# A four-layer graph network on one core: loads in 4 KB runs, a second column panel turned in place, and three small edits

## The chip, the cores and the metric

The kernel runs on one core of one Trainium2 chip. The metric is the device time of one execution in microseconds, the median of several runs. Times inside an execution come from a profile of one of them.

## The reference

Four layers run one after the other on `x` (4096 x 64) and one matrix `adj` (4096 x 4096, float32, about 1 entry in 256 not zero, the diagonal set). Each adds its result to `x` and normalizes the rows:

```python
x = _layernorm(x + L0(x, adj))   # two hops: x = tanh(concat(adj @ x, x) @ W[k])
x = _layernorm(x + L1(x, adj))   # z = dinv * (x @ W); relu(dinv * (adj.T @ z + z) + b)
x = _layernorm(x + L2(x, adj))   # terms x, adj @ x, 2 adj @ t1 - x, 2 adj @ t2 - t1, each times its weight
x = _layernorm(x + L3(x, adj))   # 8 attention heads, masked with -1e10 * (1 - adj), relu
```

`dinv` is the inverse root of the column sums of `adj` plus one. So `adj` is multiplied five times as it is (two hops, three Chebyshev terms) and once transposed (the second layer), each time with 64 columns, and each product needs the whole result of the one before.

## The kernel before

**Squares.** `adj` is cut into 8 x 8 squares of 512 x 512, 1 MB each. On TensorE the 64-wide vectors are the stationary operand and a square streams past, so a product with `adj` needs the square turned, and the product with its transpose needs it as it lies in DRAM. A square is turned by 16 transposes through PSUM, copied by ScalarE into one of four tile slots, and may be stored turned in `turned_scratch`, from where later stages load it.

**Stages.** HOP1 loads and turns all 64 squares; a square below the diagonal serves both hops at once (`is_fused`). HOP2 does the squares on and above the diagonal: those that HOP1 stored turned ("early") are loaded from `turned_scratch`, the 12 others ("again") are loaded from `adj`, turned, stored, and held for PULL. PULL multiplies the squares on and above the diagonal, as they lie, with `z` (the second layer); each row of PULL stands some squares behind that row's end in HOP2. COLUMN does the same for the squares below the diagonal, which serve as whole column panels. The rows of the second layer are then projected (`pulled_rows`), normalized on VectorE (`norm_pulled`) and give `y2`. BELOW multiplies the turned squares below the diagonal with `y2` as it becomes ready, panel by panel, which is a part of the first Chebyshev term done ahead. CHEB1, CHEB2 and CHEB3 are the three terms; each 512-row panel of them needs the one before. The tail computes features, scores and, for these inputs, a gather of one neighbour's features per row by 32 indirect DMAs, and four last norms.

**Order.** `sequence()` writes down one order of all products, and from it come all counts that semaphores wait for. TensorE, ScalarE and VectorE each go through their own list in program order, so an instruction that waits holds up what stands behind it. SP issues all loads from one queue in the order of their first use (`LOAD_LIST`); `places()` gives each load the slot that becomes free first, of 10 ring slots, and from COLUMN on of all 14, the four tile slots among them. `await_slot` lets SP wait until the last user of the load that held the slot before is done. ScalarE issues the stores, POOL the indirect loads, which wait for the last `y2`.

**Turned in place.** In COLUMN panel 0, seven squares stay in their slots after the product with `z`; `swap` turns each by 16 transposes into four PSUM banks and ScalarE copies them back over the square (L1202), so that BELOW of panel 0 needs no load. A swap waits for the copies of the swap before it. The products of BELOW are at L801, PULL at L821, COLUMN at L833, projections at L857, swaps at L938, transposes of HOP1 and HOP2 at L749, products of HOP2, CHEB at L776 and L779, the scan for the largest entries of each square (VectorE) at L1313.

**The tail.** `feats_of` (L1026) writes the features of a panel into the bank `pe_rows`, and `next_rows` lets it wait until what the bank held before has been read. VectorE reads them at L1636 and L1637, in its order behind the norm of the panel before. `inverse_root` is a seed by two integer instructions (L1275, L1276) and three Newton steps.

Of the kernel before, what the change touches and what calls it, by code (L numbers as in the profile page):

```python
# [7 lines left out]
I32 = mybir.dt.int32  # L8
# [38 lines left out]
S_H1, S_H2, S_GCN, S_ONE, S_C3 = range(5)  # L47
# [25 lines left out]

def is_early(i, k):

    return i > 3 or (k - i) % 2 == 0
# [53 lines left out]
def pulls(i):  # L130

    return [(PULL, i, c) for c in range(QUARTERS - 1, i // 2 - 1, -1)]


def column_pulls(k):
    return [(COLUMN, k, r) for r in range(k + 1, PANELS)]
# [11 lines left out]
def sequence():  # L148

    seq = squares(HOP1)  # L150
    for p, square in enumerate(HOP2_LIST):
        seq.append(square)
        for i in hop2_due(p, "pull"):
            seq += pulls(i)
    for i in late_pulls():
        seq += pulls(i)
    seq += column_pulls(6) + column_pulls(5) + column_pulls(4) + pulls(ROW_ORDER[HOP2][-1])
    seq += column_pulls(3) + column_pulls(2) + column_pulls(1) + belows(6) + belows(5) + belows(4)
    seq += column_pulls(0) + belows(3) + belows(2) + belows(1) + belows(0)
    return seq + squares(CHEB1) + squares(CHEB2) + CHEB3_LIST  # L160
# [12 lines left out]
def last_scan(load):  # L173

    if len(load) == 4:
        return max(SCAN_NO[HOP1, load[1], k] for k in (2 * load[2], 2 * load[2] + 1))
# [3 lines left out]
def is_paired(stage, i, k):  # L180

    return stage == HOP1 and (i > 0 or k > 1)


def loads_of(item):
# [3 lines left out]
    if is_paired(*item):  # L189
        return [(HOP1, i, c // 2, half) for half in range(2)]  # L190
    if stage == PULL:
        return [(HOP2 if is_again(i, k) else PULL, i, k) for k in pair(i, c)]
    if stage == BELOW:
        return [(BELOW, i, r) if i else (COLUMN, i, r) for r in pair(i + 1, c)]
    return [item]

# [116 lines left out]
def bank_order():  # L313
# [13 lines left out]
    rows += [("pulled", k) for k in range(PANELS - 1, -1, -1)]  # L327
# [35 lines left out]
def build(nc, x, adj, w_hop, w_gcn, b_gcn, w_cheb, w_gat, att_self, att_neigh, b_gat, out):  # L363
    ctx = ExitStack()
    with ctx:
# [29 lines left out]
        stack = sb("stack", [P, 5, F])  # L395
# [149 lines left out]
        def lying(square, m):  # L545

            if not is_paired(*square):
                return slot_of(SLOT[square])[:, m, :]
            _, i, k = square
            start = SLOT[HOP1, i, k // 2, m // 2] * TILE + (2 * (m % 2) + k % 2) * PANEL  # L550
# [22 lines left out]
        def unnormed_of(i):  # L573
            return second_hop[:, :, :] if ROW_ORDER[CHEB3].index(i) % 2 else spare[:, 0, :, :]

# [39 lines left out]
        def _(sp):  # L615
# [19 lines left out]
            def load(square):  # L635
# [9 lines left out]
                if stage in (HOP1, PULL) or square in TURN_NO:  # L645
                    source = adj[i * PANEL:(i + 1) * PANEL, k * PANEL:(k + 1) * PANEL]
                elif stage == COLUMN:
                    source = adj[k * PANEL:(k + 1) * PANEL, i * PANEL:(i + 1) * PANEL]
# [79 lines left out]
        def _(pe):  # L728
# [54 lines left out]
            def multiply_below(item):  # L783
# [10 lines left out]
                for b in range(PB):  # L794
                    for r in held:
                        square = (BELOW, k, r) if k else (COLUMN, k, r)
                        have(square)
                        if k == 0 and b == 0:
                            pe.wait_ge(swapped_back, PB * r)
                        lone = len(held) == 1  # L800
                        ins = pe.matmul(bank[side(b if lone else r), :], vectors[:, k * PB + b, 0, :],  # L801
                                        slot_of(SLOT[square])[:, b, :], start=(b <= lone), stop=(b >= PB - 1 - lone))
                ins.then_inc(multiplied, 1)

            def pull_row(i):

                pe.wait_ge(z_ready, ROW_ORDER[HOP2].index(i) + 1)
                for item in pulls(i):
# [7 lines left out]
                    held = loads_of(item)  # L816
                    for m in range(PB):
                        for square in held:
                            have(square)
                            lone = len(held) == 1  # L820
                            ins = pe.matmul(bank[side(m if lone else square[2]), :], z[:, i * PB + m, :],  # L821
                                            slot_of(SLOT[square])[:, m, :], start=(m <= lone), stop=(m >= PB - 1 - lone))
                    ins.then_inc(pulled, 1)

            def pull_column(k):

                pe.wait_ge(evacuated, PB * len(TURN_LIST))
                need(pe, column_taken, PANELS - 2 - k - 1)
                for square in column_pulls(k):
                    r = square[2]  # L830
                    have(square)
                    for m in range(PB):
                        ins = pe.matmul(bank_of(square)[side(m), :], z[:, r * PB + m, :], slot_of(SLOT[square])[:, m, :],  # L833
                                        start=(r == k + 1 and m < 2), stop=(r == PANELS - 1 and m >= 2))
# [73 lines left out]
            def pulled_rows(k):  # L908
                next_rows(("pulled", k))
                if k == PANELS - 1:  # L910
                    pe.wait_ge(sent_taken, len(SENT))
                    project(F, [(pulled_acc[:, k // 2, :], wb[:, W_GCN, F * (k % 2):F * (k % 2) + F])])
                else:
                    pe.wait_ge(pull_joined, PANELS - 1 - k)
                    project(F, [(pulled_sums[:, k % CUTS, :], stack[:, S_GCN, :])])

            def below_rows(k, swaps=()):

                pe.wait_ge(y2_ready, PANELS - k)
                for at, item in enumerate(belows(k)):  # L920
                    multiply_below(item)
                    for r in swaps[at:at + 1]:
                        swap(r)

            def swap(r):

                n, square = r - 1, (COLUMN, 0, r)
                for b in range(PB):
# [4 lines left out]
                    elif b == 2:  # L933
                        pe.wait_ge(column_taken, PANELS - 2)
                    elif b == 3:
                        pe.wait_ge(column_taken, PANELS - 1)
                    for m in range(PB):
                        ins = pe.transpose(swap_bank(b)[:, m * P:(m + 1) * P],  # L938
                                           slot_of(SLOT[square])[:, m, b * P:(b + 1) * P], ident[:, :])
                    ins.then_inc(swapped, 1)  # L940

            pull_column(6)
            pull_column(5)
            pull_column(4)
            pull_row(ROW_ORDER[HOP2][-1])
            pulled_rows(7)
# [796 lines left out]
```

## Time and profile before

| | |
|---|---|
| median of 3 runs | 1043.7 us (1041.61 to 1045.08) |
| the profiled execution | 1043.66 us |
| its span | 1041.8 us |
| TensorE busy | 927.4 us (89%) |
| VectorE, ScalarE busy | 485.1 us (47%), 261.8 us (25%) |
| DMA moved | 375.64 MB, mean 361 GB/s |
| loads from `turned_scratch`, from `adj` | 153 and 128, 1 MB each |
| stores to `turned_scratch` | 64, 1 MB each |

The span is what lies between the first and the last instruction of the profiled execution; all times in the rows are microseconds from its start. PE is TensorE's products and transposes, PEld its weight loads, DVE VectorE, ACT ScalarE, POOL GpSimd, SP the engine that issues the loads.

### The profile page before, as it was taken

What the parts mean: (1) busy time and instruction counts of PE and PEld (TensorE: products, weight loads), DVE (VectorE), ACT (ScalarE), POOL (GpSimd) and SP (SyncE); (2) the same over time, 40 slices, a digit from 0 to 9 for tenths busy, and PEclk for the clock granted to TensorE, in tenths of its full rate; (3) what the DMA queues carried; (4) which work ended last, traced back from release to release, by engine and by line L of the source; (5) the groups of instructions that cost most, each with busy time, mean ns of one, the idle gap of its engine ahead of it and who ended that gap; (6) DMA issues with size and microseconds to landing.
All of it is one profiled execution on the core that took longest, in us unless ns stands there. A gap on an engine that the chain in (4) does not pass through costs nothing.

```text
span 1041.8 us, 11917 instructions
## 1 busy us (share of the span) xinstructions
PE 927.4 (89%) x4290; PEld 457.8 (44%) x4290; DVE 485.1 (47%) x1313; ACT 261.8 (25%) x709; POOL 74.6 (7%) x88
## 2 busy tenths in 40 slices
PE   5999999998999999898788899999999999999600
PEld 4565665665665434333223353444444444334300
DVE  6786856666531535435256433342124211455545
ACT  3676655554544412211000130000000000000000
POOL 4000000000000000000000010111102200000173
PEclk9999999999999999999999999999999999999855
DMA  9999999999999999999999999999989998995012
GB/s 308 398 417 419 420 421 420 422 422 420 423 420 403 375 393 400 408 412 391 387 387 406 409 418 421 421 388 348 349 294 361 368 353 318 372 422 211 17 37 44
DMA packets 99599, 375.64 MB, mean 361 GB/s; under 512 B 19344, under 2 KB 19408, under 8 KB 71760
## 3 DMA queue, kind: packets, MB, share of 16 engines
q1 hardware_dynamic: 86352, 297.81, 73.7%
q10 hardware_dynamic: 9216, 67.11, 15.3%
q0 software_dynamic: 3968, 9.90, 2.9%
q8 instruction: 36, 0.59, 0.2%
q14 instruction: 27, 0.22, 0.1%
HBM read 305.59 MB, written 69.21 MB: 360 GB/s over the span
## 4 chain that ended last, share of the span: by engine, by line
PE 77%; DMA 13%; POOL 3%; DVE 3%; issue 3%; ACT 0%; SPq 0%; POOLq 0%; DVEq 0%; ACTq 0%
PE pe_far L776 28%; PE pe_near L779 18%; DMA arena<-in_adj_dram 13%; PE pe_turn L749 10%; PE pe_rows L857 4%; POOL vectors L722 3%; PE pe_more L749 3%; PE pe_far L779 2%; PE pe_far L821 2%; PE pe_more L821 2%; PE pe_turn L801 2%; PE pe_near L801 2%; PE pe_flip L850 1%; PE pe_rows L1026 1%; PE pe_turn L938 1%
## 5 line engine op out<-in xcount | busy, mean ns | idle before, releaser
L776 PE MATMUL pe_far<-arena,vectors 128*128 128x512 f32 x672 | 296.9, 595 | 0.6 <-DVE vectors L1580 0.5
L779 PE MATMUL pe_near<-arena,vectors 128*64 128x512 f32 x880 | 212.3, 608 | 7.6 <-ACT half_sums L1135 5.0
L776 PEld LDWEIGHTS pe_far<-arena,vectors 128*128 128x128 f32 x672 | 124.9, 191 | 143.3 <-issue 142.3
L1313 DVE MAX8 top<-arena 128x8 f32<-128x512 f32 x256 | 158.3, 681 | 61.7 <-DMA arena<-in_adj_dram 58.4
L1110 ACT ACTIVATE arena<-pe_turn 128x512 f32<-128x512 f32 x240 | 137.1, 595 | 138.2 <-PE pe_turn L749 137.0
L749 PE MATMUL pe_turn<-ident,arena 128*128 128x128 f32 x960 | 124.6, 281 | 16.9 <-issue 9.6
L749 PEld LDWEIGHTS pe_turn<-ident,arena 128*128 128x128 f32 x960 | 109.3, 144 | 59.0 <-issue 47.6
L779 PEld LDWEIGHTS pe_near<-arena,vectors 128*64 128x64 f32 x880 | 56.1, 137 | 111.2 <-issue 84.0
L712 POOL DMA_INDIRECT pulled_sums<-in_adj_dram,cut_no_u x32 | 30.5, 952 | 793.0 <-DVE vectors L1305 586.6
L1567 DVE TENSOR_TENSOR sums<-pe_far,sums 64x512 f32<-64x512 f32 x14 | 9.6, 683 | 150.4 <-PE pe_far L776 150.4
L833 PE MATMUL pe_turn<-arena,vectors 128*64 128x512 f32 x224 | 54.0, 603 | 14.0 <-DMA arena<-in_adj_dram 13.9
L749 PE MATMUL pe_more<-ident,arena 128*128 128x128 f32 x256 | 40.2, 281 | 0.0
L821 PE MATMUL pe_more<-arena,vectors 128*64 128x512 f32 x152 | 38.6, 595 | 1.3 <-DMA arena<-in_adj_dram 1.3
L1110 ACT ACTIVATE arena<-pe_more 128x512 f32<-128x512 f32 x64 | 38.7, 605 | 0.4 <-PE pe_more L749 0.3
L1110 ACT ACTIVATION_READ_ACCUMULATOR arena<-pe_turn 128x1 f32 x192 | 38.7, 202 | 0.1
L821 PE MATMUL pe_far<-arena,vectors 128*64 128x512 f32 x136 | 34.1, 596 | 4.5 <-DMA arena<-in_adj_dram 2.9
L1385 DVE TENSOR_TENSOR sums<-sums,half_sums 64x512 f32<-64x512 f32 x16 | 11.0, 686 | 56.8 <-ACT sums L1137 56.6
L833 PEld LDWEIGHTS pe_turn<-arena,vectors 128*64 128x64 f32 x224 | 14.4, 136 | 49.6 <-DMA arena<-in_adj_dram 29.6
L857 PEld LDWEIGHTS pe_rows<-stack,sums 128*128 128x128 f32 x192 | 23.8, 194 | 22.8 <-issue 22.8
L722 POOL DMA_INDIRECT vectors<-feats_scratch,neighbour_u x32 | 32.7, 1021 | 9.9 <-issue 9.4
L749 PEld LDWEIGHTS pe_more<-ident,arena 128*128 128x128 f32 x256 | 31.5, 146 | 0.0
L857 PE MATMUL pe_rows<-stack,sums 128*128 128x64 f32 x192 | 26.8, 283 | 4.2 <-issue 2.4
(180 smaller groups left out, 679.5 us busy)
## 6 DMA issues: line engine op xcount, KB each, us to landing
arena<-turned_scratch SPq DMA_DIRECT2D x153, 1024.0 KB, 10.2
arena<-in_adj_dram SPq DMA_DIRECT2D x128, 1024.0 KB, 18.3
turned_scratch<-arena ACTq DMA_DIRECT2D x64, 1024.0 KB, 8.4
vectors<-in_x_dram SPq DMA_DIRECT2D x8, 128.0 KB, 14.1
feats_scratch<-below SPq DMA_DIRECT2D x8, 128.0 KB, 3.0
out_dram<-shared SPq DMA_DIRECT2D x4, 256.0 KB, 2.6
pulled_sums<-in_adj_dram,cut_no_u POOLq DMA_INDIRECT x32, 7.9
vectors<-feats_scratch,neighbour_u POOLq DMA_INDIRECT x32, 2.4
```

The costliest lines, as they stand in the source:

```text
L712: pool.indirect_dma_start(cuts[:, b % CUTS, :], None, adj_cuts, bass.IndirectOffsetOnAxis(cut_no_u[:, b:b + 1], 0))\
L722: pool.indirect_dma_start(attended[:, b, :], None, feats_dram[:, :], bass.IndirectOffsetOnAxis(neighbour_u[:, b:b + 1], 0))\
L749: ins = pe.transpose(turn_bank(use)[:, m * P:(m + 1) * P], lying(square, m)[:, b * P:(b + 1) * P], ident[:, :])
L776: ins = pe.matmul(bank[:, :], vectors[:, k * PB + b, slot:slot + 2, :].rearrange("p a f -> p (a f)"), tile, start=(first and b == 0), stop ...
L779: ins = pe.matmul(bank[side(b), :], vectors[:, k * PB + b, slot, :], tile, start=(first and b < 2), stop=(last and b >= 2))
L801: ins = pe.matmul(bank[side(b if lone else r), :], vectors[:, k * PB + b, 0, :], slot_of(SLOT[square])[:, b, :], start=(b <= lone), stop=( ...
L821: ins = pe.matmul(bank[side(m if lone else square[2]), :], z[:, i * PB + m, :], slot_of(SLOT[square])[:, m, :], start=(m <= lone), stop=(m ...
L833: ins = pe.matmul(bank_of(square)[side(m), :], z[:, r * PB + m, :], slot_of(SLOT[square])[:, m, :], start=(r == k + 1 and m < 2), stop=(r ...
L857: ins = pe.matmul(pe_rows[:, b, 0:width], source[:, b * P:(b + 1) * P], w, start=(e == 0), stop=(e == len(terms) - 1))
L1110: act.activation(tile_of(square)[:, b, :], turn_bank(use)[:, :], ACT.Copy, accum_out=total if square[0] == HOP1 else None).then_inc(evacua ...
L1313: ins = dve.max(top8[:, m, :], lying(square, m))
L1385: ins = dve.tensor_tensor(to, to, half_of(stage, i)[half, :], ALU.add)
```

## The change

- **Pairs.** The "again" squares are chosen in whole column pairs (`AGAIN`), and all loads of PULL, COLUMN and the again squares take two squares side by side, in two halves of rows, so that a row of a load is 4 KB of DRAM in one run in place of 2 KB. A pair of PULL on the diagonal of an odd row holds the square left of it too, which leaves COLUMN; COLUMN goes by pairs of column panels, row 7 first. The again squares stay 12.
- **Column panel 1 turned in place.** COLUMN's last pair of panels holds panels 0 and 1, and both are turned in place, 12 swaps in place of 7; BELOW of panel 1 needs no load then, and BELOW of panel 0 needs (0,1) only. All BELOW stands behind all COLUMN. `pulled` rows come in the order 6 to 0, then 7.
- **Four first squares** of HOP1 load singly, where two did.
- **Last features** go to the bank `pe_turn[0]`, and wait only for the reading of their own panel's Chebyshev rows.
- **Root seed**: one instruction in place of two.

Lists and loads:

```diff
+AGAIN = {0: (2, 3), 1: (2, 3), 2: (3,), 3: (3,)}
 def is_early(i, k):
-    return i > 3 or (k - i) % 2 == 0
+    return k // 2 not in AGAIN.get(i, ())
...
-def column_pulls(k):
-    return [(COLUMN, k, r) for r in range(k + 1, PANELS)]
+def column_pulls(c):
+    return [(COLUMN, c, r) for r in range(PANELS - 1, 2 * c + 1, -1)]
...
-    seq += column_pulls(6) + column_pulls(5) + column_pulls(4) + pulls(ROW_ORDER[HOP2][-1])
-    seq += column_pulls(3) + column_pulls(2) + column_pulls(1) + belows(6) + belows(5) + belows(4)
-    seq += column_pulls(0) + belows(3) + belows(2) + belows(1) + belows(0)
+    seq += column_pulls(2) + column_pulls(1)[:-1] + pulls(ROW_ORDER[HOP2][-1]) + column_pulls(1)[-1:]
+    seq += column_pulls(0) + belows(6) + belows(5) + belows(4) + belows(3) + belows(2) + belows(1) + belows(0)
...
 def is_paired(stage, i, k):
-    return stage == HOP1 and (i > 0 or k > 1)
+    return stage == HOP1 and (i > 0 or k > 3) or stage == HOP2 and is_again(i, k)
+def is_swapped(k, r):
+    return k < 2 and r > 1
+SWAPS = [(k, r) for k in (1, 0) for r in range(2, PANELS)]
+Y2_ORDER = (6, 5, 4, 3, 2, 1, 0, 7)
...
     if is_paired(*item):
-        return [(HOP1, i, c // 2, half) for half in range(2)]
+        return halves(HOP1 if stage == HOP1 else PULL, i, c // 2)
     if stage == PULL:
-        return [(HOP2 if is_again(i, k) else PULL, i, k) for k in pair(i, c)]
+        return halves(PULL, i, c)
+    if stage == COLUMN:
+        return halves(COLUMN, c, i)
     if stage == BELOW:
-        return [(BELOW, i, r) if i else (COLUMN, i, r) for r in pair(i + 1, c)]
+        return [load for r in pair(i + 1, c)
+                for load in (halves(COLUMN, r, i // 2) if is_swapped(i, r) else [(BELOW, i, r)])]
+def halves(stage, i, c):
+    return [(stage, i, c, half) for half in range(2)]
```

TensorE:

```diff
 def pull_row(i):
-                    for m in range(PB):
-                        for square in held:
-                            have(square)
+                    for load in loads_of(item):
+                        have(load)
+                    for m in range(PB):
+                        for k in pair(0, item[2]):
...
 def swap(n):
+                k, r = SWAPS[n]
                 for b in range(PB):
                     if n:
                         pe.wait_ge(swapped_back, PB * (n - 1) + b + 1)
...
-            pull_column(6)
-            pull_column(5)
-            pull_column(4)
+            pull_column(column_pulls(2))
+            pull_column(column_pulls(1)[:-1])
             pull_row(ROW_ORDER[HOP2][-1])
-            pulled_rows(7)
-            pull_column(3)
+            pull_column(column_pulls(1)[-1:])
             pulled_rows(6)
-            pull_column(2)
+            pull_column(column_pulls(0)[:1])
             pulled_rows(5)
-            pull_column(1)
+            pull_column(column_pulls(0)[1:3])
             pulled_rows(4)
+            pull_column(column_pulls(0)[3:5])
+            pulled_rows(3)
+            pull_column(column_pulls(0)[5:])
             below_rows(6)
-            pulled_rows(3)
             below_rows(5)
             pulled_rows(2)
             below_rows(4)
-            pull_column(0)
+            swap(0)
             pulled_rows(1)
-            swap(1)
-            below_rows(3, (2, 3))
+            below_rows(3, (1, 2))
             pulled_rows(0)
-            below_rows(2, (4, 5, 6))
-            below_rows(1, (7,))
-            below_rows(0)
+            below_rows(2, (3, 4, 5))
+            pulled_rows(7)
+            below_rows(1, (6, 7, 8))
+            swap(9)
+            below_rows(0, (10, 11))
...
 def feats_of(i):
-                next_rows(("feats", i))
+                if i == ROW_ORDER[CHEB3][-1]:
+                    pe.wait_ge(rows_taken, ROWS_NO["f3", i] + 1)
+                else:
+                    next_rows(("feats", i))
```

VectorE (ScalarE's lists follow the new order of columns and swaps; the columns' sums are joined per pair of panels):

```diff
 def inverse_root(y, v_in, t):
-                link(dve.tensor_scalar(t.bitcast(U32), v_in.bitcast(U32), 1, None, ALU.logical_shift_right))
-                link(dve.tensor_scalar(y.bitcast(I32), t.bitcast(I32), -1.0, float(0x5F3759DF), ALU.mult, ALU.add))
+                link(dve.tensor_scalar(y.bitcast(I32), v_in.bitcast(I32), -0.5, float(0x5F3759DF), ALU.mult, ALU.add))
...
 def raise_diagonal(i):
+                for half, load in enumerate(halves(PULL, i, i // 2)):
+                    dve.wait_ge(loaded[SLOT[load]], 16 * LOADS[load])
...
+            join_pulled(2)
             norm_pulled(6)
             norm_pulled(5)
+            join_pulled(1)
             norm_pulled(4)
             add_below(6)
+            add_below(5)
             norm_pulled(3)
+            add_below(4)
+            join_pulled(0)
             norm_pulled(2)
+            add_below(3)
             norm_pulled(1)
             norm_pulled(0)
+            add_below(2)
+            norm_pulled(7)
+            add_below(1)
+            add_below(0)
```

## Rows read from the trace of the kernel before

**Rows 1.** The page's 40 slices, busy tenths of TensorE and of the DMA.

```profile
PE   5999999998999999898788899999999999999600
...
DMA  9999999999999999999999999999989998995012
```

**Rows 2.** Windows by stage: length, busy of each engine, granted clock, DMA share, GB/s.

```profile
40.00:300.00 260.00, 255.48 (x1423) 158.56 (x1422) 172.56 (x414) 152.94 (x478) 0.00 (x0) 0.99 1.02 421
...
372.00:494.00 122.00, 113.81 (x560) 47.50 (x557) 56.08 (x153) 24.02 (x45) 0.00 (x0) 1.00 1.04 404
494.00:550.00 56.00, 44.54 (x192) 13.87 (x192) 20.80 (x67) 1.79 (x3) 0.00 (x0) 1.00 1.05 388
...
586.00:642.00 56.00, 55.69 (x312) 26.98 (x308) 20.48 (x55) 15.05 (x29) 3.08 (x3) 1.00 1.01 420
642.00:766.00 124.00, 122.59 (x376) 55.54 (x376) 35.13 (x72) 9.46 (x16) 14.15 (x15) 1.00 0.97 375
766.00:890.00 124.00, 121.61 (x361) 53.84 (x362) 33.15 (x73) 5.08 (x9) 13.24 (x14) 1.00 0.90 338
...
250.00:251.00 1.00, 1.00 (x6) 1.00 (x5) 1.00 (x2) 1.00 (x5) 0.00 (x0) 0.50 1.03 422
```

**Rows 3.** Timeline of TensorE: start, length, instruction, idle before and its end.

```profile
487.16 5.70 PE L833 MATMUL pe_turn<-arena,vectors 128*64 128x512 f32 x24
...
585.60 1.94 PE L833 MATMUL pe_turn<-arena,vectors 128*64 128x512 f32 x8 [0.74 <-DMA arena<-in_adj_dram]
...
642.48 1.94 PE L779 MATMUL pe_near<-arena,vectors 128*64 128x512 f32 x8 [0.79 <-DVE below L1492]
```

**Rows 4.** DMA issues between 367.5 and 368; the last column is us to landing.

```profile
arena<-in_adj_dram SPq DMA_DIRECT2D x1, 1024.0 KB, 5.3
```

**Rows 5.** DMA issues between 770 and 779, where the queue runs empty.

```profile
arena<-turned_scratch SPq DMA_DIRECT2D x3, 1024.0 KB, 4.8
```

**Rows 6.** The chain that ended last, 587 to 632: start, length, what.

```profile
587.54 1.04 PE pe_rows L857 x8
...
611.69 3.58 PE pe_near L801 x16
...
617.17 3.58 PE pe_turn L801 x16
...
631.39 3.43 PE pe_turn L801 x16
```

**Rows 7.** Timeline of TensorE around two waits for loads.

```profile
248.52 1.55 PE L749 MATMUL pe_turn<-ident,arena 128*128 128x128 f32 x12 [2.90 <-issue]
...
255.42 1.47 PE L749 MATMUL pe_turn<-ident,arena 128*128 128x128 f32 x12
...
260.60 1.47 PE L749 MATMUL pe_turn<-ident,arena 128*128 128x128 f32 x12
...
504.76 3.65 PE L821 MATMUL pe_far<-arena,vectors 128*64 128x512 f32 x14 [1.57 <-DMA arena<-in_adj_dram]
```

**Rows 8.** Timeline: TensorE's third turn, and VectorE at 248.

```profile
22.07 2.79 PE L749 MATMUL pe_turn<-ident,arena 128*128 128x128 f32 x12 [5.12 <-issue]
...
248.55 2.47 DVE L1313 MAX8 top<-arena 128x8 f32<-128x512 f32 x4 [7.62 <-DMA arena<-in_adj_dram]
```

**Rows 9.** Timeline of all engines in the tail.

```profile
978.54 0.38 ACT L1223 ACTIVATE flipped_y<-pe_flip 128x256 f32<-128x256 f32 x1 [2.90 <-PE pe_flip L1017]
...
979.17 0.17 DVE L1275 TENSOR_SCALAR root_t<-root_x 128x4 uint32<-128x4 uint32 x1
979.38 0.17 DVE L1276 TENSOR_SCALAR spread<-root_t 128x4 int32<-128x4 int32 x1
...
981.69 0.21 DVE L1637 TENSOR_TENSOR att<-pe_rows,spread 128x64 f32<-128x64 f32 x1
981.96 2.00 PE L1026 MATMUL pe_rows<-gat_w,flipped_y 128*128 128x80 f32 x8 [3.46 <-DVE att L1637]
...
983.99 0.42 DVE L1636 TENSOR_TENSOR below<-pe_rows,spread 128x256 f32<-128x256 f32 x1 [2.09 <-PE pe_rows L1026]
```

## The prediction on record

> **What bounds the kernel now.** I read the page's slices first: TensorE is busy nine tenths and the DMA engines are full in nearly every slice until the tail [rows 1], so a share of busy time decides nothing here, and I cut the span by stage [rows 2]. In the first hop (40 to 300) both are full and the DMA moves 421 GB/s. From 372 to 586 TensorE has gaps and the DMA is full at 404 and then 388 GB/s: here loads set the pace. From 586 to 642, the products below the diagonal, TensorE has no gap, and in the two Chebyshev stages after it hardly one. So the change must be judged at two places: when the last column load lands (585.56, the moment at which the waiting product of [rows 3] starts), and how long TensorE takes from there to the first Chebyshev product at 642.48 [rows 3]. That is 56.9 us.
>
> **The loads up to the last column.** One load is 1 MB (1.0486e6 bytes): 2.70 us at 388 GB/s, 2.50 us at 420. I write down both load lists from the code. Before, PULL (0,0) is issued at 367.5 and lands 5.3 us later [rows 4], at 372.8. From there to COLUMN (0,7) the list holds 53 loads from adj and 21 from turned_scratch (six of them for BELOW 6, 5, 4, which stand ahead of column 0), and 6 tiles are stored: 53 x 2.70 + 27 x 2.50 = 210.6 us, against 585.56 - 372.8 = 212.8 measured. The 2.2 left over I keep. After the change the same stretch, from the first half of the pair (0,0) on, has 53 halves in 4 KB runs, 16 turned tiles and 5 stores: the BELOW loads now stand behind all columns, and the sixth store falls before. The price of a 4 KB half: the only stretch that has them is the first hop, 421 GB/s with the stores mixed in, 2.50 us; the other bound is that nothing changes, 2.70. I take 2.50, since it is the same kind of load. Sum: 74 x 2.50 + 2.2 = 187.2, so the last column lands at 560.0, 25.6 us earlier (10.6 of it from the rate, 15.0 from six BELOW loads moved back). Could TensorE hold it up? It started its columns at 487 [rows 3]; with four more squares in the pulls and 11 column pairs, the last row's pull and four projections still ahead that is 487 + 6.9 + 37.7 + 6.9 + 4.2 = 543, so loads still decide. At nothing, because this load-bound stretch covers them: three joins instead of seven on VectorE, two diagonal adds in place of one (8 x 0.7 = 5.6 us if all came to light), the projections by other weights.
>
> The Trainium skill, "DMA: Bandwidth & Descriptors", section Specifications, states that transfers of 512 B or more already run at line rate. By that the longer runs would gain nothing and the sum would be 10.6 us higher; [rows 2] differ, 388 against 421, but the second has stores in it. This is one of the rivals below.
>
> **After the last column: slots.** Here the change gives it all back, and more. The arena has 14 slots. Every half of column panel 0 (six row pairs, two halves each: 12 slots) now holds panels 0 and 1 of the tiles that are turned in place, and its last reader is in below_rows(0), at the very end. The rule that gives a load the slot that is free first leaves two slots, those of COLUMN (1,4), to all 16 BELOW loads, one after the other; before, seven slots were held and seven ran free. SP issues in order, so each load waits for TensorE's last product from its slot, and TensorE waits for the load. The queue is empty then; the nearest row of a load with nothing ahead of it is 4.8 us from issue to landing [rows 5], and a second one issued with it comes 2.5 later, 7.3.
>
> What TensorE can do meanwhile: a pair of squares takes 3.43 us, a lone one half of that, a swap of 16 transposes 1.90 (pair and swap have a pitch of 5.48, less 3.58), a projection 1.05 [rows 6]. In program order the waits are: (5,7) after (6,7), 4.8; (4,5), behind one projection, 3.75; (4,7), 4.8; (3,4) and (3,5), behind a swap and a projection, 7.3 - 2.95 = 4.35; (3,6) and (3,7), behind a swap, 5.4; (2,3), behind swap and projection, 1.85; (2,5), behind a swap, 2.9; (2,6) and (2,7), 5.4. Sum 33.25. After that panels 1 and 0 need no load but (0,1), long there. VectorE does not add: norm_pulled(3) now stands behind add_below(5), which waits for the late product, but below_rows(3) is some 18 us behind that, and a norm (8 instructions of some 0.45 us, 11 of 0.20, as their like in [rows 9]) takes about 6. ScalarE's four copies of a swap are covered by the pair behind it, except at swap 9, which follows swap 8 at once.
>
> **The clock.** After a wait of 2.90 us TensorE's granted clock was 0.50 (1.2 GHz) from 250 to 251, and the stretch from one turn to the next was 6.90 us against 5.18 right after: 1.7 us lost; behind the wait of 1.57 us at 504.76 the stretch's clock is 1.00 [rows 2, 7]. Seven of my eight waits are 2.9 us or longer: 7 x 1.7 = 11.9. Bounds: 0 if none costs anything, and twice as much, since the waits are up to 5.4 us long and the clock may fall before the product starts.
>
> TensorE from the last column's landing to the first Chebyshev product: 3.43 for the last column pair, 28 squares 48.04 (12 pairs, 4 lone), 12 swaps 22.8, 4 projections 4.2, waits 33.25, clock 11.9, the last addition 0.8: 124.4, against 56.9. So +67.5, and the two places together are +41.9.
>
> **Chebyshev stages:** the prefetch is thinner, but four slots come free 8.8 us before the end and four more 3.4 before, so the first fused squares have landed; these stages have DMA to spare (375 and 338 GB/s) [rows 2]. Nothing.
>
> **First squares loaded singly.** The third turn waited until 22.07, 5.12 us [rows 8]. Starting up to 5 us earlier moves work ahead, but the DMA is full from there on, and at 245 TensorE and VectorE (7.6 us) wait for loads [rows 7, 8]; what is won at the start is waited for there. I take 0; bounds -5.0, and +0.4 for two more squares in 2 KB runs (2 x 0.2).
>
> **Tail.** The last features started at 981.96, behind VectorE's reading of the features before them; with their own bank they can start when the flip is copied, at 978.92, and end long before VectorE is free. The last reading then follows L1637 at 981.75 (the shorter seed, one instruction of 0.20, taken off) in place of 983.99: 2.24 us. The final norm behind the gathers saves another 0.20 [rows 9]. The other roots are covered by TensorE. Sum -2.4.
>
> **Total:** 41.9 + 0 - 2.4 = +39.5 us. The profiled execution took 1043.66 us around a span of 1041.8, and the median of the three runs is 1043.7, the same: 1043.7 + 39.5 = 1083.2, forecast 1083.
>
> **Rivals.** *Two slots suffice* (ends on the other side, chance 0.06): the loads for BELOW land inside TensorE's work. Then waits and clock fall away, 39.5 - 33.25 - 11.9 = -5.7, and the time is 1038.0. It decides where waits and clock together cost less than 5.7 us; against it stand 4.8 us for a load alone and eight loads or couples of loads in series. *The run length does nothing* (0.12): the column stretch is slow for another reason than its 2 KB runs, so the last column lands 10.6 later: 1094. This is what the skill's page named above would have; against it, the first hop reads the same tensor at 421 GB/s. *Pairs hold up the front* (0.06): a pull now waits for two halves, a late diagonal for two adds; with the 5.6 us of adds and one load of 2.7 to 5 us the last column lands some 10 later: 1093. It needs loads to stop queueing between 372 and 560, where the profile before shows a full queue. *About no change* (0.03): the two-slot waits overlap by half or more, and the clock stays up: 1044.
>
> **Numbers.** The forecast has the remaining 0.73. Its own range, with clock 0 to 23.8 and the start's 5 us, goes from 1066 to 1095; landing times in a queue with one or two loads are seen for three loads only, and 1 us more or less in eight steps is 8 each way, so I widen to 1058 and 1106, which takes in both slower rivals and leaves the two others and the ends, about 2 in 10. About 0.3% is what a measurement of this kernel can tell from no change. Slower 0.91, same 0.03, faster 0.06.
>
> **What would show it.** Right: the last column product near 560; from there eight waits of TensorE for DMA arena<-turned_scratch at L801's place, 2 to 5.4 us each, 33 in sum; SP waiting for the products of BELOW between its loads, each landing in about 5 us; the granted clock at 0.5 in parts of that stretch; DMA far below 420 GB/s there; the last features before 981 plus the shift. Wrong: TensorE without gaps there, or loads that land in 2 to 3 us; a column pitch still at 5.4 us per pair; the Chebyshev stage starting with waits for loads.

## The result and the profile after

| | before | after |
|---|---|---|
| median of 4 runs | 1043.4 us (1041.6 to 1045.1) | 1092.9 us (1086.2 to 1095.2) |
| ratio | | 1.046 (95% interval 1.041 to 1.051) |
| profiled execution, span | 1043.66, 1041.8 us | 1086.18, 1084.4 us |
| DMA moved | 375.64 MB | 370.41 MB |

The change costs 4.6%, and the page's slices show at once where. TensorE's busy share, its granted clock and what the DMA moved:

```profile
PE   6799999999999999887876679999999999999800
...
PEclk8899999999999999999996989999999999999955
DMA  9999999999999999999983443999998999998022
GB/s 304 400 414 422 419 420 422 423 421 423 423 417 407 373 416 418 415 417 409 409 354 135 179 171 129 376 421 422 412 336 303 376 350 334 335 423 335 14 41 45
```

In [rows 1] the DMA is full or nearly so from the first slice to the tail. Now four slices, 569 to 678 us, run at 129 to 179 GB/s, and TensorE is not full either in three of them. Neither engine is the limit there; something stands between them. The windows by stage (length, busy of PE, PEld, DVE, ACT, POOL, clock, DMA share, GB/s) give its size:

```profile
40.00:300.00 260.00, 260.00 (x1453) 161.37 (x1452) 173.63 (x417) 156.67 (x490) 0.00 (x0) 1.00 1.02 420
...
494.00:561.00 67.00, 52.20 (x246) 20.36 (x245) 24.09 (x82) 1.58 (x3) 0.00 (x0) 1.00 1.03 410
561.00:689.90 128.90, 99.04 (x466) 45.62 (x466) 40.01 (x116) 25.38 (x49) 3.08 (x3) 0.88 0.46 173
689.90:813.90 124.00, 122.71 (x376) 55.52 (x376) 34.97 (x72) 9.46 (x16) 14.17 (x15) 1.00 0.99 401
```

The columns now move 410 GB/s, where [rows 2] have 388. The Chebyshev stages are as they were. All that is lost lies in the 128.9 us between, which were 56.9 before. TensorE's timeline there (start, length, instruction, idle time before and what ended it), first the last two column pairs, then the waits of the products below the diagonal, then the first Chebyshev product:

```profile
555.97 3.65 PE L864 MATMUL pe_turn<-arena,vectors 128*64 128x512 f32 x16 [1.48 <-DMA arena<-in_adj_dram]
...
561.07 3.65 PE L864 MATMUL pe_turn<-arena,vectors 128*64 128x512 f32 x16 [0.41 <-DMA arena<-in_adj_dram]
...
571.23 6.56 PE L829 MATMUL pe_turn<-arena,vectors 128*64 128x512 f32 x14 [3.96 <-DMA arena<-turned_scratch]
...
582.83 3.68 PE L829 MATMUL pe_far<-arena,vectors 128*64 128x512 f32 x8 [2.82 <-DMA arena<-turned_scratch]
...
591.38 5.03 PE L829 MATMUL pe_more<-arena,vectors 128*64 128x512 f32 x14 [3.54 <-DMA arena<-turned_scratch]
...
603.76 3.65 PE L829 MATMUL pe_near<-arena,vectors 128*64 128x512 f32 x14 [1.44 <-DMA arena<-turned_scratch]
...
615.30 5.01 PE L829 MATMUL pe_turn<-arena,vectors 128*64 128x512 f32 x14 [1.84 <-DMA arena<-turned_scratch]
...
626.04 3.68 PE L829 MATMUL pe_near<-arena,vectors 128*64 128x512 f32 x8 [2.99 <-DMA arena<-turned_scratch]
...
645.62 5.21 PE L829 MATMUL pe_near<-arena,vectors 128*64 128x512 f32 x14 [1.47 <-DMA arena<-turned_scratch]
...
689.88 1.94 PE L805 MATMUL pe_near<-arena,vectors 128*64 128x512 f32 x8 [0.80 <-DVE below L1517]
```

Two things are to be seen. Before nearly every product up to 646 us TensorE waits for a load; and behind six of these eleven waits the same instructions take longer: eight matmuls 3.68 us in place of 1.94, fourteen 5.03 in place of 3.65. The granted clock says why: 0.50 (1.2 GHz) in place of 1.00 (2.4 GHz). Three of those stretches and, for comparison, a later one without waits for loads:

```profile
571.00:576.00 5.00, 4.77 (x12) 1.47 (x13) 0.00 (x0) 0.00 (x0) 0.00 (x0) 0.50 0.00 0
583.00:586.00 3.00, 3.00 (x8) 0.88 (x8) 1.07 (x5) 0.00 (x0) 0.00 (x0) 0.50 0.47 199
626.00:629.00 3.00, 2.96 (x8) 0.86 (x8) 2.69 (x8) 0.00 (x0) 0.00 (x0) 0.50 0.33 139
655.00:685.00 30.00, 29.31 (x177) 15.46 (x174) 7.96 (x22) 12.39 (x24) 3.08 (x3) 1.00 0.39 139
```

TensorE's waits from 561 to 690, summed (us in total, times, longest):

```profile
PE pe_near L829 <- DMA arena<-turned_scratch: 10.2, 5, 3.0
PE pe_turn L829 <- DMA arena<-turned_scratch: 9.8, 4, 4.0
PE pe_more L829 <- DMA arena<-turned_scratch: 3.5, 1, 3.5
PE pe_far L829 <- DMA arena<-turned_scratch: 2.8, 1, 2.8
```

The same of SP, which issues the loads, from 555 to 690:

```profile
SPq L679 <- PE pe_near L829: 74.1, 6, 23.0
SPq L679 <- PE pe_turn L829: 37.7, 5, 12.0
```

And the loads issued from 561 to 650, the last column being the median us from issue to landing:

```profile
arena<-turned_scratch SPq DMA_DIRECT2D x13, 1024.0 KB, 4.9
```

TensorE waits 26.3 us for loads, in 11 places, while SP waits for TensorE's products before it may issue the next load, and a load then needs 4.9 us, as those of [rows 5], where the queue runs empty (4.8). The two wait for each other in turn.

### The profile page after: what moved, and what is told of

It reads as the page before. It is cut to its first block, busy times and chain, and to the rows that moved or that the text cites. A ratio compares the mean times of both kernels' runs of the same rounds, so it can differ in the third digit from the quotient of the medians.

```text
span 1084.4 us, 12055 instructions
## 1 busy us (share of the span) xinstructions
PE 944.2 (87%) x4370; PEld 466.5 (43%) x4370; DVE 474.8 (44%) x1283; ACT 269.7 (25%) x725; POOL 73.4 (7%) x88
## 2 busy tenths in 40 slices
DMA packets 83009, 370.41 MB, mean 342 GB/s; under 512 B 19265, under 2 KB 19329, under 8 KB 55809
## 4 chain that ended last, share of the span: by engine, by line
PE 73%; DMA 18%; POOL 3%; DVE 2%; issue 2%; SPq 1%; ACT 0%; POOLq 0%; DVEq 0%; ACTq 0%
PE pe_far L802 27%; PE pe_near L805 17%; DMA arena<-in_adj_dram 12%; PE pe_turn L775 10%; DMA arena<-turned_scratch 5%; PE pe_rows L888 4%; PE pe_turn L829 3%; POOL vectors L748 3%; PE pe_more L775 2%; PE pe_far L805 2%; PE pe_near L829 2%; PE pe_far L848 2%; PE pe_flip L881 1%; PE pe_more L848 1%; SPq L689 1%
## 5 line engine op out<-in xcount | busy, mean ns | idle before, releaser
L805 PE MATMUL pe_near<-arena,vectors 128*64 128x512 f32 x880 | 211.7, 608 | 8.0 <-ACT half_sums L1169 5.0
L864 PE MATMUL pe_turn<-arena,vectors 128*64 128x512 f32 x192 | 43.8, 597 | 11.6 <-DMA arena<-in_adj_dram 11.6
L848 PE MATMUL pe_far<-arena,vectors 128*64 128x512 f32 x160 | 36.3, 595 | 7.0 <-DVE arena L1458 5.5
L829 PE MATMUL pe_turn<-arena,vectors 128*64 128x512 f32 x112 | 32.9, 679 | 9.8 <-DMA arena<-turned_scratch 9.8
L775 PE MATMUL pe_more<-ident,arena 128*128 128x128 f32 x256 | 39.5, 278 | 0.0
L848 PE MATMUL pe_more<-arena,vectors 128*64 128x512 f32 x160 | 36.2, 595 | 3.6 <-DVE arena L1458 3.6
L829 PE MATMUL pe_near<-arena,vectors 128*64 128x512 f32 x88 | 25.8, 680 | 10.2 <-DMA arena<-turned_scratch 10.2
```

Of the source, the lines that this page charges most:

```text
L775: ins = pe.transpose(turn_bank(use)[:, m * P:(m + 1) * P], lying(square, m)[:, b * P:(b + 1) * P], ident[:, :])
L805: ins = pe.matmul(bank[side(b), :], vectors[:, k * PB + b, slot, :], tile, start=(first and b < 2), stop=(last and b >= 2))
L848: ins = pe.matmul(bank[side(k), :], z[:, i * PB + m, :], lying((PULL, i, k), m), start=(m == 0), stop=(m == PB - 1))
L864: ins = pe.matmul(bank_of(item)[side(k), :], z[:, r * PB + m, :], lying((COLUMN, r, k), m), start=(r == PANELS - 1 and m == 0), stop=(r == ...
```

## The experiments

Milestones are those of each kernel's profile: the start of the last column product, and that of the first Chebyshev product. The times are medians; ratios are to the kernel before on the same chip, and kernels measured on different chips are compared by them.

| kernel | us | ratio (interval) | last column | first Chebyshev |
|---|---|---|---|---|
| before | 1043 | 1 | 585.60 | 642.48 |
| after | 1092.9 | 1.046 (1.041 to 1.051) | 561.07 | 689.88 |
| none turned in place | 1035.4 | 0.994 (0.992 to 0.995) | 562.54 | 639.49 |
| two slots more | 1049.6 | 1.006 (1.004 to 1.008) | 563.55 | 653.47 |
| belows ahead | 1071.0 | 1.027 (1.026 to 1.029) | in one group from 571.60 | 673.41 |
| two edges alone | 1040.0 | 0.997 (0.996 to 0.999) | 586.33 | 643.21 |
| four swaps | 1031.8 | 0.990 (0.988 to 0.991) | 562.09 | 635.53 |
| halves of pairs cut, 4 KB | 1038.9 | 0.998 (0.995 to 1.000) | 561.85 | 638.62 |
| halves of pairs cut, 2 KB | 1049.4 | 1.008 (1.005 to 1.010) | 572.27 | 649.01 |
| four early swaps | 1032.1 | 0.992 (0.989 to 0.995) | 564.51 | 635.34 |
| six early swaps | 1036.4 | 0.995 (0.993 to 0.997) | 569.90 | 642.76 |
| sums sooner | 1033.4 | 0.991 (0.989 to 0.993) | 565.63 | 635.81 |

Two more kernels, in which every load is cut in two, took 1278 and 1311 us; they stand under "Run length, first try".

The theory: two slots are left for the loads below the diagonal. The rival: TensorE's own added work, the swaps, sets the stage.

**Two slots more.** Nothing of the change is undone; only the slots for the loads below the diagonal are doubled, in the memory of the buffer `low`, for whose last reader SP then waits once (not shown).

```diff
+MORE = 2
...
-        slots = range(SLOTS if square[0] >= COLUMN else RING)
+        slots = range(SLOTS + MORE if square[0] == BELOW else SLOTS if square[0] >= COLUMN else RING)
...
-        low = sb("low", [P, PANELS, PANEL])
+        low = arena[:, SLOTS * TILE:(SLOTS + MORE) * TILE].rearrange("p (a n) -> p a n", n=PANEL)
```

> All of the change, and two slots more for the loads below the diagonal (in the memory of the buffer low, which lies idle then): four instead of two. If two slots are the cause: a count by hand with 4.85 us from a free slot to a landed square and 2.56 us between landings gives 34 us of waits with two slots and 2 us with four, so the 26 us of waits for these loads fall below 5, the stage of 129 us shrinks to 97 to 106, the clock in it rises, and the time is 1054 to 1064. If TensorE's added work sets the stage, the waits shrink but the swaps' copies or the next step are waited for instead: 1080 to 1092.

The stage falls from 128.8 to 89.9 us, the time by 43. The window of that stage has the clock at 1.00:

```profile
563.50:653.50 90.00, 83.48 (x466) 41.41 (x466) 39.98 (x116) 25.38 (x49) 3.08 (x3) 1.00 0.65 248
```

and of TensorE's waits from 400 to 700 one of 1.1 us is for a load below the diagonal:

```profile
PE pe_near L832 <- DVE below L1520: 1.9, 1, 1.9
PE pe_turn L832 <- DMA arena<-turned_scratch: 1.1, 1, 1.1
```

All 12 swaps are still in it. So of the change's loss of 50 us at the median, 43 hang on two slots. Of the 71.9 us by which the stage had grown, 33 stay: the work that the change moved there or added, the five further swaps (9.5 us at 1.90 each) among it, and some waits for VectorE. The fall is larger than either theory had it (1049.6 against 1054 to 1064, and the stage 89.9 against 97 to 106): with the 25 us of waits for loads all 12 us of the lower clock went too.

**None turned in place**, which frees all twelve slots and loads all 28 squares.

```diff
 def is_swapped(k, r):
-    return k < 2 and r > 1
+    return False
```

> No square of column panels 0 and 1 is turned in place: the twelve swaps go, all 28 squares below the diagonal are loaded singly, and the halves of the columns give up their slots as soon as their column products are done. If the changed kernel's loss is TensorE waiting for loads that have only two slots: from the last column (561 us) the 28 loads run one behind the other at 2.56 us each, 71.7 us, the waits become one long stretch bound by transfers, the first Chebyshev-1 product stands at 633 to 640, and the time is 1028 to 1036. If the loss is TensorE's own added work (twelve swaps, 22.8 us, and the clock), the stage falls by 23 to 30 us from 129 and the time is 1056 to 1064.

The first theory's numbers came: 639.49 and 1035.4. The stage is 77.0 us, 28 loads at 2.56 being 71.7, with the DMA full:

```profile
562.50:639.50 77.00, 62.82 (x274) 22.93 (x274) 39.96 (x116) 0.60 (x1) 3.08 (x3) 0.93 1.01 421
```

Here the limit has passed from the slots to the transfers: TensorE has 62.8 us of work in 77, and its last wait in the stage is for a load. Its longest is for VectorE, though, which stands little behind the transfers as a limit:

```profile
606.80 5.63 PE L829 MATMUL pe_near<-arena,vectors 128*64 128x512 f32 x16 [6.33 <-DVE below L1515]
...
635.06 3.65 PE L829 MATMUL pe_turn<-arena,vectors 128*64 128x512 f32 x14 [1.49 <-DMA arena<-turned_scratch]
```

The change without its second part is 0.6% faster than the kernel before.

**Belows ahead.** The six loads for panels 6, 5 and 4 go back ahead of the last column pair.

```diff
-    seq += column_pulls(0) + belows(6) + belows(5) + belows(4) + belows(3) + belows(2) + belows(1) + belows(0)
+    seq += belows(6) + belows(5) + belows(4) + column_pulls(0) + belows(3) + belows(2) + belows(1) + belows(0)
```

TensorE's list follows it.

> All of the change, but the six single squares of panels 6, 5 and 4 are loaded and multiplied ahead of the last column pair, where the kernel before had them. If two slots are the cause: these six loads then find free slots, the last column square lands about 15 us later (576), and the stage behind it loses six squares (10 us) and the waits of those six loads (about 13 us): first Chebyshev-1 product 8 to 12 us earlier than 690, time 1074 to 1084. If the added work of TensorE is the cause, the stage loses the six squares only while the columns end 15 us later: 1088 to 1100.

The direction is the slots', the size larger than I had it: the first Chebyshev product stands 16.5 us earlier, where 8 to 12 were expected, and 1071.0 lies below both ranges. Two rows of the waits from 400 to 700 carry it, 13.6 us in six places instead of 26.3 in eleven:

```profile
PE pe_turn L829 <- DMA arena<-turned_scratch: 6.8, 3, 3.1
PE pe_near L829 <- DMA arena<-turned_scratch: 6.8, 3, 3.1
```

**Two edges alone**: the kernel before with the edits of its two ends.

```diff
-    return stage == HOP1 and (i > 0 or k > 1)
+    return stage == HOP1 and (i > 0 or k > 3)
```

and the last features' bank and the root seed as in the change.

> The kernel before with the two edits at the ends alone: four first squares singly, the last features into a bank of their own, the shorter root seed. By the prediction's steps the start gives nothing and the tail 2.4 us: 1041. By the trace of the changed kernel, whose first second-hop product stood 2.8 us earlier, the start gives 2.8 us and the tail 2.4 us or more: 1036 to 1039, second-hop product at 313. If neither is on the path that ends last: 1043 to 1044.

1040.0, 2.8 us less (interval 1.5 to 4.3): between the two expectations. In its profile the second hop's first product stands at 315.48, hardly earlier than before (315.86), and what lies behind the first Chebyshev product is 3.6 us shorter. The eleven profiles with four single first squares, the two kernels with all loads cut left aside, have that product anywhere from 312.50 to 315.48, 314.0 in the mean; the kernel before was profiled once. So the start is worth perhaps 2 us, and one profile of the kernel before can't tell that from nothing.

**Four swaps.** If slots and transfers are what matters, there is a best number of swaps: each saves a load of 2.56 us and costs TensorE 2 us and, for each row of squares, two slots.

```diff
 def is_swapped(k, r):
-    return k < 2 and r > 1
+    return k < 2 and r in (2, 3)
```

> The change with four swaps only: of panels 0 and 1 the squares of rows 2 and 3, whose four halves come last, are turned in place; the other eight are loaded (24 loads below the diagonal, ten free slots). If slots and transfers set the stage: behind the last column (562) transfers take 24 times 2.56, 61 us, and TensorE 28 squares, four swaps and four projections, 60 us, both under the 77 us of the kernel with none in place: first Chebyshev-1 product at 627 to 632 and 1024 to 1029. If TensorE's added swaps were the loss, it would come out above the kernel with none in place, 1037 to 1044.

1031.8: faster than with no swap (0.988 to 0.991 against 0.992 to 0.995), so four swaps are a gain and not a loss. It has the lowest median here, though four early swaps and sums sooner, below, can't be told from it. It misses my range by 3 us. The stage is 73.4 us in place of 65 to 70, with waits for VectorE, whose norms of `y2` and sums stand in one order:

```profile
581.85 0.66 PE L968 MATMUL pe_far<-ident,arena 128*128 128x128 f32 x4 [1.22 <-DVE below L1516]
...
607.58 3.65 PE L829 MATMUL pe_near<-arena,vectors 128*64 128x512 f32 x16 [2.38 <-DVE below L1516]
...
635.53 1.94 PE L805 MATMUL pe_near<-arena,vectors 128*64 128x512 f32 x8 [0.79 <-DVE below L1516]
```

**Run length, first try.** All loads are cut in two, the turned squares by partitions (64 and 64).

```diff
-                    sp.dma_start(slot_of(SLOT[square]).rearrange("p m n -> p (m n)"), turned_dram[r, c])\
-                        .then_inc(loaded[SLOT[square]], 16)
+                    for part in range(2):
+                        half = slice(part * P // 2, (part + 1) * P // 2)
+                        sp.dma_start(slot_of(SLOT[square])[half].rearrange("p m n -> p (m n)"), turned_dram[r, c][half])\
+                            .then_inc(loaded[SLOT[square]], 16)
```

> The kernel with none in place, each load of 1 MB cut into two transfers on the same semaphore, runs kept at their length (4 KB for the halves of pairs, 8 KB for turned squares). It is the comparison for the next kernel. If a transfer's number costs nothing beside its bytes: 1033 to 1039. If each further transfer costs something: 288 of them at 0.05 us or more, 1048 and above.

> As the kernel with halved transfers, but the 64 halves of pairs behind the first hop are cut by column, so that their runs are 2 KB again while everything else stays. If run length sets the rate, a pair of the last columns takes 5.40 us instead of 5.12, the last column lands 5 to 9 us later, and the time is 4 to 10 us above the kernel with halved transfers. If run length does nothing (every run here is far over 512 bytes), the pitch stays at 5.12 and the two agree within 2 us.

Both miss by far. The executions of the first range from 1204 to 1357 us, of the second from 1225 to 1358, so nothing on the run length can be read from them. The cut of the turned squares is the likely reason, and the second try, which leaves them whole, bears it out: in the first hop, which loads none of them, the first kernel still moves 415 GB/s; in the Chebyshev stages, which load hardly anything else, 286, with the DMA engines full.

```profile
40.00:300.00 260.00, 256.76 (x1429) 158.92 (x1426) 170.75 (x410) 154.10 (x482) 0.00 (x0) 0.99 1.02 415
...
700.00:900.00 200.00, 166.51 (x497) 65.31 (x498) 49.15 (x107) 9.45 (x16) 17.25 (x18) 0.94 1.02 286
```

**Run length, second try.** Turned squares stay whole; only the halves of pairs are cut, over all 128 partitions, by row blocks (4 KB runs) or by columns (2 KB, shown here), the latter behind the first hop. The base is the kernel with none turned in place.

```diff
+                    for part in range(2):
+                        m, n = slice(part, part + 1), slice(0, two)
+                        if square[0] != HOP1:
+                            m, n = slice(0, 2), slice(part * PANEL, (part + 1) * PANEL)
+                        sp.dma_start(whole[:, m, n], piece[:, m, n]).then_inc(loaded[SLOT[square]], 16)
```

> The kernel with none in place, where only the halves of pairs are cut, into two transfers of 512 KB over all 128 partitions with 4 KB runs; turned squares stay whole. If the cut over 64 partitions each was what slowed the turned squares before: 1033 to 1040, and the pairs of the last columns at 5.12 us as uncut. If a larger number of transfers was what cost: above 1060.

> The same with the 64 halves behind the first hop cut by column, so that their runs are 2 KB. If run length sets the rate: pitch of the last columns 5.3 to 5.5 us in place of 5.12, and 4 to 10 us above the kernel with 4 KB runs. If it does nothing: pitch 5.12 and the same time within 2 us.

The number of transfers costs little, as expected (1038.9 against 1035.4, on another chip), and with whole turned squares the first Chebyshev stage moves 418 GB/s:

```profile
640.00:764.00 124.00, 122.13 (x379) 55.87 (x376) 36.07 (x73) 9.46 (x16) 14.18 (x15) 1.00 1.01 418
```

The run length costs 10.5 us, a little more than the 4 to 10 expected. The stretch of the columns in both, first with 4 KB runs, then with 2 KB:

```profile
494.00:561.80 67.80, 55.80 (x264) 21.57 (x260) 25.15 (x83) 1.58 (x3) 0.00 (x0) 1.00 1.03 410
```

```profile
494.00:572.00 78.00, 62.76 (x290) 23.77 (x286) 27.80 (x88) 1.58 (x3) 0.00 (x0) 0.98 1.05 388
```

Two successive column pairs with 4 KB runs, and two with 2 KB:

```profile
551.60 3.65 PE L868 MATMUL pe_turn<-arena,vectors 128*64 128x512 f32 x16 [0.43 <-DMA arena<-in_adj_dram]
...
556.72 3.65 PE L868 MATMUL pe_turn<-arena,vectors 128*64 128x512 f32 x16 [1.47 <-DMA arena<-in_adj_dram]
```

```profile
561.45 3.65 PE L868 MATMUL pe_turn<-arena,vectors 128*64 128x512 f32 x16 [0.73 <-DMA arena<-in_adj_dram]
...
566.87 3.65 PE L868 MATMUL pe_turn<-arena,vectors 128*64 128x512 f32 x16 [1.77 <-DMA arena<-in_adj_dram]
```

A pitch of 5.12 us against 5.42, 0.15 us per MB; the last column lands 10.4 us later, 0.16 for each of the 64 halves.

**Early swaps**: four or six swaps between the column products, where TensorE waits for transfers; and the former with VectorE's sums of panel 2 ahead of the norm of panel 0. They turn the squares of rows 7 and 6 (and 5), whose halves come first, in place of rows 2 and 3, and through other PSUM banks.

```diff
-            pull_column(column_pulls(0)[1:3])
+            swap(0)
+            pull_column(column_pulls(0)[1:2])
+            swap(1)
...
```

```diff
             norm_pulled(1)
-            norm_pulled(0)
             add_below(2)
+            norm_pulled(0)
```

> Four swaps as in the kernel with four, but of rows 7 and 6, whose halves come first, and done between the products of the last column pair, where TensorE waits 0.4 to 1.5 us per pair for a transfer (13 us in 68). If TensorE sets the stage behind the last column (65 us of work in 73): it loses 7.6 us there, transfers (24 times 2.56, 61 us) come level, first Chebyshev-1 product at 626 to 630, time 1021 to 1027. If the swaps push the last column back instead: 1030 to 1034, as with four swaps behind it.

> Six such early swaps, rows 7, 6 and 5: 22 loads of squares below the diagonal, 56 us, TensorE 58 us behind the last column, and two swaps more between the columns, 11.4 us of swaps against 13 us of waits. If it fits: 1016 to 1023. If the last column is pushed back by the two further swaps: no better than with four early, 1021 to 1030.

> The kernel with four early swaps, where VectorE adds the three sums of panel 2 ahead of the norm of panel 0 instead of behind it. If what kept the early swaps from paying is the wait of 6.34 us for VectorE at 604.99 (the third product of panel 2 needs the first one's bank), it goes, the first Chebyshev-1 product stands 5 to 6 us earlier, at 629 to 631, and the time is 1025 to 1028. If transfers hold the stage there anyway (24 loads at 2.56 from 562 end at 624, the last two products behind them at 628), the same wait returns in front of the loads: 1029 to 1034.

All three miss the time hoped for. The first and the last fall into the range of their rival, 1030 to 1034 and 1029 to 1034; six come out above both ranges, with the last column 7.8 us later than four late swaps have it. With four, the stage behind the last column is 2.6 us shorter than with four late swaps, but the last column stands 2.4 later, and two rows of TensorE show the rest: the first with four early swaps, the second, of the last kernel, 13 us further on.

```profile
604.99 6.06 PE L830 MATMUL pe_near<-arena,vectors 128*64 128x512 f32 x16 [6.34 <-DVE below L1522]
```

```profile
617.68 5.31 PE L830 MATMUL pe_turn<-arena,vectors 128*64 128x512 f32 x16 [3.05 <-DVE below L1522]
```

The wait that was removed came back at the next sum behind the next norm, followed by a product at the lower clock (5.31 us where 3.60 is usual). The rival's time came, but not for its reason: it had TensorE wait for loads there, and TensorE waits for none. Waits for VectorE's order now hold that stage; a shorter chain of norms was not tried.

## Why the prediction was right, and where it was off

The mechanism was right, the sum of the profiled execution 3 us short: -24.5 + 71.9 - 4.8 = +42.6, where -25.6 + 67.5 - 2.4 = +39.5 was predicted. The median, 1092.9, is 10 us above the forecast of 1083: another 6.7 us lie between the profiled execution and the median, and are open (below).

- **The last column** was predicted for 560.0 and stands at 561.07. Six loads moved behind give 15.0 as worked out. The rate was mis-sized: 2.56 us per MB (410 GB/s), not the first hop's 2.50, so 53 x 0.14 = 7.4 us in place of 10.6; a start that was 2.8 us earlier in this profile makes up for most of it, which is luck. The rival that the run length does nothing is refuted by the pitch of 5.42 against 5.12 us where nothing else differs. The Trainium skill, "DMA: Bandwidth & Descriptors", section Specifications, has line rate from 512 B on. Here 2 KB runs moved 388 GB/s and 4 KB runs 410 in the two kernels that differ in nothing else, and the measurement decides.
- **The waits.** Two slots, SP behind TensorE, loads of about 5 us: all three are in the trace, and doubling the slots removes nearly all of the waits. The term was 33.25 us in eight waits of 1.85 to 5.4; TensorE stands still for 26.3 us in eleven, of 0.9 to 4.0. The rest of the term shows elsewhere. Six pairs of squares are torn: TensorE does two matmuls with the first square, waits for the second, and does fourteen. The first lines show one (from 632.54 to 638.11, wait taken off, 4.66 us), the last two a whole pair (3.58):

```profile
632.54 1.07 PE L829 MATMUL pe_turn<-arena,vectors 128*64 128x512 f32 x2
634.53 3.65 PE L829 MATMUL pe_turn<-arena,vectors 128*64 128x512 f32 x14 [0.91 <-DMA arena<-turned_scratch]
638.11 0.66 PE L968 MATMUL pe_far<-ident,arena 128*128 128x128 f32 x4
...
653.50 3.65 PE L829 MATMUL pe_turn<-arena,vectors 128*64 128x512 f32 x16
657.08 0.66 PE L968 MATMUL pe_far<-ident,arena 128*128 128x128 f32 x4
```

Over the six pairs the difference is 6.4 us, and 26.3 + 6.4 = 32.7, so the term was near in sum: part of it is TensorE slowed, and not stopped.

- **The clock** was put at 11.9 and measured 12.2: from 571.23 to 645.62 eight groups of products and transposes are 2.9, 1.7, 0.5, 1.4, 1.4, 1.7, 1.0 and 1.6 us longer than their like at full clock. The sum agrees better than its parts: seven waits at 1.7 us were predicted, and there are six slow stretches, of 1.4 to 2.9 us, 2.0 in the mean. Nor does the length of the wait just before decide alone: two matmuls behind the wait of 3.10 us at 612.41 still run at full clock, and the fourteen at 615.30, behind 1.84 us more, begin at 0.50.
- **TensorE's own work** was put at 79.3 us; 128.8 - 26.3 - 6.4 - 12.2 less 2.6 of other waits leaves 81.3. A pair with a swap behind it takes 5.48, not 5.33 as my two terms had it: 12 x 0.15 = 1.8. "VectorE does not add" failed: it and ScalarE add the 2.6 us of waits. With two slots more, 89.9 less 5.6 of waits not counted and 3.3 for one torn pair and two that take as long leave 81.0, the same.
- **First squares**: 0 taken, 0.4 to 3.4 us measured over eleven profiles against one; inside the bounds, and the step that what is won is waited for again held only in part. The pause of 2.90 us near 250 of [rows 7] has gone and one of 6.05 us at 34.80 has come.
- **Tail**: from the first Chebyshev product to the reduction that starts the last part it is 340.75 us in place of 343.32, 2.6 less where 2.24 was predicted. Behind the reduction 53.8 in place of 56.0, where 0.20 was predicted; ten other kernels with the same tail have 54.9 to 55.6, so about 1 us of this is usual and I found no cause for the rest.
- **Pairs hold up the front** came only as waits for the adds on the diagonal, up to 3.0 us each, that transfers cover. **Chebyshev stages** did not move, as predicted.

The median of the runs is 6.7 us above the profiled execution, the fastest of the four. Where that lies is open: the runs of the kernel with belows ahead, which has waits of the same kind, agree within 2 us.

## What to carry to other kernels

Count slots over time, not only bytes: data kept in place until the end takes its slot from every load in between, and a queue in order then turns into a round trip per load (4.9 us here, where the transfers are 2.56). Price a wait of TensorE with the product behind it: here 26 us of waits cost 12 more by the clock and 6 by torn pairs. If a step exchanges loads for work on an engine, look for the number of exchanges at which both are level, rather than all or none (of none, four and twelve late swaps, four was the fastest here).

## What was not expected of the hardware

- The run length of a load matters at 2 KB already: 388 GB/s against 410 at 4 KB, with 421 where whole squares of 8 KB runs are loaded.
- Cutting a 1 MB load into two transfers of 64 partitions each went with 286 GB/s from 700 to 900 us, in the Chebyshev stages, where the kernel with whole turned squares moves 418 in the first of them, with the DMA engines full in both; halves of pairs cut over all 128 partitions kept their pitch of 5.12 us. The cause was not looked for.
